# Spare 16-bit products at two places of TensorE's last stages, the loads of the first batch in another order, and the tables of a hand-set schedule rewritten, in one core's attention and FP4 feed-forward kernel

## The diff under test

Four things are changed.

1. A new job "warm" stands at steps 88 and 100 of the last batch's tables, first in its step. It makes 6 products of 128 x 512 in 16-bit form from operands that lie there anyway, into the bank `misc`; nobody reads them.
2. In the first batch SP's list is reordered: the rows of maxima of the second unit (chunk 1 of the first quad) stand ahead of the operand loads of the third and fourth quad, and the residual's first half and the next tokens ahead of those rows.
3. `W_STEP`: the third product with the values in a quad (its narrow one, 128 columns) stands at step 5 of the quad instead of 6. `EARLY`: two s tiles of the first batch are made a step earlier.
4. Some 75 numbers of the job tables are changed, mostly by one to three steps.

```diff
-    W_STEP = [3, 5, 6, 6, 10, 11, 12, 15, 16, 17, 17, 18]
+    W_STEP = [3, 5, 5, 6, 10, 11, 12, 15, 16, 17, 17, 18]
...
-        "gate": [4, 8, 17, 25, 30, 35, 41, 48], "up": [6, 14, 22, 27, 32, 37, 42, 50], "clamp": [5, 8, 17, 27, 32, 36, 44, 49],
+        "gate": [4, 8, 17, 25, 30, 35, 41, 48], "up": [6, 14, 22, 27, 32, 37, 42, 50], "clamp": [4, 8, 20, 27, 32, 36, 44, 49],
...
+    TAIL_WARM = {"warm": [88, 100]}
...
-            scratch_out(0, 3)
-            operands_in(0, 2)
-            operands_in(0, 3)
             residual_in(0, 0)
-            residual_in(0, 1)
             next_tokens_in(0)
             max_rows_in(0, 1)
+            operands_in(0, 2)
+            scratch_out(0, 3)
+            operands_in(0, 3)
+            residual_in(0, 1)
...
+                if kind == "warm":
+
+                    for _ in range(WARM):
+                        nc.tensor.matmul(to[:, :], ident16[:, :], q_part[0][:, 0:CHUNK], start=True, stop=True)
+                    return
```

More of the change, by code:

```diff
@@ L31 @@
 LEAD = 6
+WARM = 6
 FIRST_W = 2
@@ L204, in build @@
     }
     TAIL_FFN = {
-        "gate": [64, 65, 72, 72, 83, 83, 87, 91], "up": [66, 70, 73, 77, 85, 85, 87, 93], "clamp": [64, 66, 72, 72, 83, 83, 88, 93],
-        "ln": [65, 68, 73, 75, 84, 86, 88, 93], "sig": [66, 68, 73, 75, 84, 86, 88, 93], "h": [68, 70, 74, 77, 85, 86, 92, 95],
-        "amax": [68, 70, 75, 77, 85, 86, 93, 95], "hwide": [68, 70, 75, 77, 85, 86, 93, 95], "hinv": [69, 71, 75, 77, 85, 87, 93, 95],
-        "hdiv": [69, 71, 75, 78, 85, 90, 93, 95], "hexp": [69, 73, 76, 78, 85, 92, 93, 98], "hmagic": [69, 73, 76, 78, 85, 92, 93, 98],
@@ L210, in build @@
-        "hround": [69, 76, 78, 78, 88, 92, 98, 100], "ht": [74, 78, 79, 79, 89, 97, 100, 102],
+        "gate": [64, 65, 72, 72, 83, 83, 87, 93], "up": [66, 70, 73, 77, 85, 85, 87, 93], "clamp": [64, 66, 72, 72, 83, 84, 88, 93],
+        "ln": [65, 68, 73, 76, 84, 86, 88, 93], "sig": [66, 68, 73, 76, 84, 86, 88, 93], "h": [68, 70, 74, 78, 85, 86, 92, 95],
+        "amax": [69, 70, 74, 78, 85, 86, 93, 95], "hwide": [69, 70, 76, 78, 85, 86, 93, 95], "hinv": [69, 71, 76, 78, 85, 87, 93, 95],
+        "hdiv": [69, 71, 76, 78, 85, 90, 93, 95], "hexp": [69, 71, 76, 78, 85, 91, 93, 99], "hmagic": [69, 73, 76, 78, 85, 92, 93, 99],
@@ L211, in build @@
+        "hround": [69, 73, 76, 78, 85, 92, 95, 99], "ht": [74, 78, 79, 79, 88, 97, 100, 102],
     }
     TAIL_LAST = {
-        "x1t": [60, 63, 79, 81], "down": [85, 86, 98, 103],
+        "x1t": [60, 63, 79, 80], "down": [85, 86, 100, 105],
     }
     TAIL_NORM = {
-        "lnstat0": [52, 54, 76, 76], "lnmean": [54, 54, 76, 76], "lnrstd": [54, 54, 76, 76], "lnnorm": [54, 54, 79, 79], "xamax": [54, 54, 79, 79],
-        "xinv": [54, 54, 81, 81], "xdiv": [55, 56, 81, 81], "xexp": [58, 59, 81, 81], "xmagic": [59, 60, 81, 81], "xround": [59, 62, 81, 82],
+        "lnstat0": [52, 54, 77, 77], "lnmean": [54, 54, 77, 77], "lnrstd": [55, 55, 77, 77], "lnnorm": [55, 55, 79, 79], "xamax": [55, 55, 79, 79],
@@ L218, in build @@
+        "xinv": [55, 55, 81, 81], "xdiv": [55, 55, 81, 81], "xexp": [58, 58, 81, 81], "xmagic": [59, 59, 81, 81], "xround": [59, 61, 81, 82],
     }
     TAIL_NORM2 = {
-        "zstat0": [86, 87, 101, 105], "zmean": [86, 87, 114, 116], "zrstd": [88, 90, 115, 116], "znorm": [90, 92, 115, 116],
+        "zstat0": [86, 87, 101, 105], "zmean": [86, 87, 114, 115], "zrstd": [87, 90, 116, 116], "znorm": [90, 92, 119, 119],
     }
+    TAIL_WARM = {"warm": [88, 100]}
     schedule = [[[] for _ in range(BODY)] for _ in range(B + 1)]
@@ L248, in build @@
         else:
-            for table in (TAIL_FFN, TAIL_LAST, TAIL_NORM, TAIL_NORM2):
+            for table in (TAIL_FFN, TAIL_LAST, TAIL_NORM, TAIL_NORM2, TAIL_WARM):
                 for kind, steps in table.items():
@@ L253, in build @@
     order = {k: n for n, k in enumerate((
-        "out", "yn", "mt", "xt", "k", "krest", "q", "v", "x1t", "down", "ht", "up", "gate", "clamp", "ln", "sig", "h", "amax", "hwide", "hinv", "hdiv",
+        "warm", "out", "yn", "mt", "xt", "k", "krest", "q", "v", "x1t", "down", "ht", "up", "gate", "clamp", "ln", "sig", "h", "amax", "hwide", "hinv", "hdiv",
         "hexp", "hmagic", "hround", "lnstat0", "lnstat1", "lnmean", "lnrstd", "lnnorm", "xamax", "xinv", "xdiv", "xexp", "xmagic", "xround",
@@ L259, in build @@
             step.sort(key=lambda e: (order[e[0]], e[1], e[2]))
-    ON_PE = ("yn", "mt", "xt", "k", "q", "v", "x1t", "down", "ht", "up", "gate")
+    ON_PE = ("warm", "yn", "mt", "xt", "k", "q", "v", "x1t", "down", "ht", "up", "gate")
     def events_at(b, n):
```

18 lines of the change are left out of this document (9 added, 9 removed).

## The computation

```python
# x: [4, 1024, 128]; 16 heads of 8; latent width 64; feed-forward width 352
k_eff = (W_dq.T @ W_uq.T @ W_uk).reshape(16, 8, 64)
v_eff = transpose((W_uv.T @ W_o.T).reshape(64, 16, 8), (1, 0, 2))
c_kv = x @ W_dkv.T ;  q = (x @ W_dq.T @ W_uq.T).reshape(B, T, 16, 8)
attn = softmax(where(causal, einsum(q, k_eff) @ c_kv / sqrt(8), -inf))
x = layernorm(x + (attn @ c_kv) @ v_eff)              # first norm
gate, up = fp4_linear(x, w_gate), fp4_linear(x, w_up)
x = layernorm(x + fp4_linear(silu(gate) * up, w_down))  # second norm
# fp4_linear rounds both operands, in blocks of 16 along the last dim, to the grid 0 .5 1 1.5 2 3 4 6 times a scale
```

## The kernel as it stood

| what | value |
|---|---|
| median of 3 runs | 665.78 us (665.53 to 666.02) |
| the profiled execution | 664.24 us, of which its span of instructions 662.3 us |
| PE busy | 531.8 us, 80% of the span |
| DVE busy | 513.0 us, 77% |
| ACT busy | 440.0 us, 66% |
| POOL busy | 335.3 us, 51% |
| mean granted TensorE clock | 0.924 of full |
| chain that ended last | PE 34%, DVE 26%, issue 16%, POOL 14%, ACT 8%, DMA 1% |

### One profiled run, no edit

One profiled execution on the slowest core, in us unless ns is written; L12 is line 12 of the kernel. 1 busy time (PEld: TensorE's weight loads), 2 busy tenths in 40 slices (PEclk: granted clock), 3 DMA queues, 4 the chain that ended last, 5 costly groups with the idle time before them and its releaser, 6 DMA issues.

```text
span 662.3 us, 15225 instructions
## 1 busy us (share of the span) xinstructions
PE 531.8 (80%) x5866; PEld 246.0 (37%) x5866; DVE 513.0 (77%) x867; ACT 440.0 (66%) x663; POOL 335.3 (51%) x518
## 2 busy tenths in 40 slices
PE   6276789988798989989899899988978998695352
PEld 3133244333343434434344335334433353232232
DVE  1497689888878868788898778797979784638795
ACT  3322557777588888786688888885869788665230
POOL 5630013110456776655666866565676666617353
PEclk9656799999989999999999999999999999788586
DMA  3469004822120085020400571020200000000000
GB/s 84 105 161 221 27 2 88 203 48 59 35 72 19 12 182 146 1 58 18 122 18 3 113 181 46 4 72 26 66 3 20 2 3 3 0 17 17 0 17 16
DMA packets 33624, 37.97 MB, mean 57 GB/s; under 512 B 5344, under 2 KB 19616, under 8 KB 33552
## 3 DMA queue, kind: packets, MB, share of 16 engines
q1 hardware_dynamic: 33552, 37.00, 23.3%
HBM read 19.64 MB, written 16.78 MB: 55 GB/s over the span
## 4 chain that ended last, share of the span: by engine, by line
PE 34%; DVE 26%; issue 16%; POOL 14%; ACT 8%; DMA 1%; SPq 0%; POOLq 0%; DVEq 0%; ACTq 0%
DVE top L1044 13%; PE yt_ps L752 10%; PE ring L714 5%; PE ring L731 5%; PE misc L666 3%; ACT probs L904 3%; PE misc L684 3%; PE ring L698 2%; DVE hc L1165 1%; POOL hx L1466 1%; POOL hx L1464 1%; DVE top L1041 1%; PE misc L651 1%; POOL eg L1524 1%; POOL k_part L1406 1%
## 5 line engine op out<-in xcount | busy, mean ns | idle before, releaser
L1044 DVE TENSOR_REDUCE top<-ring 128x2 f32<-128x1024 f32 (+1 forms) x320 | 311.4, 1004 | 63.8 <-PE ring L698 32.6
L904 ACT ACTIVATE probs<-ring 128x1024 f32<-128x1024 f32 x288 | 291.5, 1025 | 75.0 <-PE ring L731 38.4
L752 PE MATMUL yt_ps<-probs,v_op 128*32 128x512 f32 (+3 forms) x1536 | 161.5, 509 | 2.6 <-ACT probs L904 2.6
L714 PE MATMUL ring<-k_op,q_op 56*128 56x512 f16 (+3 forms) x768 | 122.2, 343 | 29.1 <-DMA q_op<-scratch_q 13.1
L731 PE MATMUL ring<-q_op,k_op 59*128 59x512 bf16 (+3 forms) x768 | 120.5, 337 | 30.1 <-DVE top L1044 20.4
L714 PEld LDWEIGHTS ring<-k_op,q_op 56*128 56x128 bf16 x768 | 37.4, 94 | 136.8 <-issue 81.2
L731 PEld LDWEIGHTS ring<-q_op,k_op 59*128 59x128 f16 x768 | 37.2, 93 | 97.3 <-issue 47.7
L1519 POOL TENSOR_TENSOR r<-r,yq 128x128 f32<-128x128 f32 x32 | 14.9, 466 | 104.9 <-DVE yq L1087 104.9
L698 PE MATMUL ring<-ident,mask_s 64*128 64x64 bf16 x1024 | 57.1, 193 | 0.0
L698 PEld LDWEIGHTS ring<-ident,mask_s 64*128 64x128 bf16 x1024 | 45.8, 98 | 16.8 <-issue 2.4
L698 PEld LDWEIGHTS ring<-ident,mask_t 64*128 64x128 bf16 x1024 | 44.8, 96 | 15.2 <-issue 1.3
(11 more groups left out here) (197 smaller groups left out, 798.1 us busy)
## 6 DMA issues: line engine op xcount, KB each, us to landing
q_op<-scratch_q SPq DMA_DIRECT2D x30, 224.0 KB
k_op<-scratch_k SPq DMA_DIRECT2D x30, 224.0 KB
scratch_k<-k_part SPq DMA_DIRECT2D x32, 192.0 KB, 3.3
scratch_q<-q_part SPq DMA_DIRECT2D x32, 128.0 KB, 3.1
scratch_q<-q_part SPq DMA_DIRECT2D x16, 192.0 KB, 3.3
xp<-in_L_attn_x_dram SPq DMA_DIRECT2D x4, 512.0 KB, 4.3
r<-in_L_attn_x_dram SPq DMA_DIRECT2D x8, 256.0 KB, 3.0
out_dram<-z SPq DMA_DIRECT2D x6, 256.0 KB, 2.2
```

What stands on the lines that cost most here:

```text
L714: last = nc.tensor.matmul(ring[slot][:, e, at:at + n], q_op[lo:lo + ROWS, pair, i * P:(i + 1) * P], k_op[lo:lo + ROWS, pair, kc * CHUNK:kc ...
L752: last = nc.tensor.matmul(yt_ps[32 * q:32 * (q + 1), lo:CHUNK], v_op[:, j, 4 * a + q, :], probs[:, place[tile] % P_RING, q % 2, at:at + CH ...
L904: nc.scalar.activation(probs[:, n % P_RING, :, :], ring[slot("t", b * BODY + n)][:, :, :], ACT.Exp, scale=SCALE).then_inc(t_exp.sem, 1)
L1044: last = nc.vector.tensor_reduce(top[:, kc, :, p, i], ring[slot][:, :, at:at + w], AX.X, ALU.max)
```

## Measured

New time over old: 0.984, so faster.

The changed kernel takes 654.47 us (median of 4 runs, 654.28 to 656.27), the kernel before 665.65 us beside it: a ratio of 0.984, with a 95% interval of 0.982 to 0.986. The prediction said 656.1 us, between 651.5 and 661.5. The profiled execution has a span of 652.6 us where the one before had 662.3, so 9.7 us of the difference can be placed in the two traces.

A forecast was written before the change was run, and what follows sets the result against it. No engine is full; gains lie where the pacing engine idles, chiefly PE waiting for small rows behind big loads. Start 5.7, middle 0.7 and tail 3.2 sum to 9.6 us, giving 656.1 us, range 651.5 to 661.5.

The forecast's parts named there:

- rival B: Start: only part is gained, as DVE's next gap or late third-quad operands take back half of 5.4: about 659; chance 0.14.
- (e): Overlapped batches: the other table numbers shift by a step where the engine has other work: 0, give or take 1 us.
- (b): Overlapped batches: tile 2's clamp moves from step 17 to 20, behind POOL's rounding: a cost of 0.2 us in each of three.
- rival D: Overlapped batches: tile 2's clamp behind POOL's rounding delays a chain; 3.2 us per batch eats the whole gain; chance 0.04.
- (a): Second and third batch: second chunk's `xexp` and `xmagic` move behind k's copies, shortening DVE's `k_top` wait: 1.3 us gained.
- (d): Narrow value product a step earlier in 16 quads: moves PE work ahead of a t tile, nothing gained, at worst 3 us lost.
- (i): Very end: with both means first, POOL makes both roots in a row and one wait is left: 1.1 us gained.
- (j): Tail: spare products raise PE's clock for tile 7's transposes and the last down products: 0.8 us taken of 1.6 possible.
- (h): Tail: z of pair 2 no longer stands ahead of tile 7's rounding, on which the last transposes wait: 0.4 us gained.
- (f): Tail: `zstats` leaves the way of the rounding of `xq`: 0.2 us net gained.
- (g): Tail: `hexp` of tile 2 moves ahead of the clamp, into DVE's idle time there: 0.7 us gained.
- Rival A: Tail: the spare products bring nothing, the rest as forecast: 656.9 us; chance 0.18.

The follow-up runs named there:

- the second set: The changed kernel itself, run again unaltered beside three edited versions of it: 654.81 us, ratio 0.982 to the kernel before.

## Afterwards

### Why the prediction was right, and where it was not

**The start** (5.4 + 0.3 predicted). The mechanism is the one named: the same rows on an empty queue, and PE starts 4.88 us earlier. The rows were issued at 61.01 instead of 60.72. I had taken 2.9 us from issue to t tile; it was 3.07, and DVE's reduction ahead of that tile ended only at 63.31, so it couldn't have been much earlier. Over 13 traced executions with the new order of DMAs the first batch added 4.6 to 6.4 us of lead, 5.35 on average, each against the one trace of before. Alone it gave 4.67 us in the trace and 3.4 by the median (1.7 to 4.6), less than I had said in either. The difference of the two is not explained: the traced execution was the quickest of its 12, of the kernel before there is one trace, and the untraced runs may have lost what the traced ones kept. No operand load came late, so rival B doesn't hold.

**The middle** (0.7 predicted). This sum was mis-sized. Where the clock doesn't fall the tables add 0.25 and 0.26 us in the second and third batch and 2.2 in the fourth, 2.7 together; with the tables undone the median rose by 3.9. The largest gains lie under (e), where I had written 0: the steps 36 to 48 are 0.67 us shorter in the second and third batch and 1.2 in the fourth; which number of the tables makes them wasn't tried. The term (b) had the wrong place. I gave 0.2 us a batch for the clamp. It costs 1.22 at its place, of which 0.56 remains, in the second and third batch, and in the fourth it gains 0.2, so some 0.8 in all against 0.6. I had looked at DVE's wait for `h`, which hardly changed (2.84, now 2.89), and not at ACT, where the logarithm stands ahead of the next exponential. This is rival D's mechanism at a sixth of the price it needed. The term (a) had half of it: DVE's two rows on k in the second batch, first two of the changed kernel, then the second of the kernel before (its first is in the earlier trace rows):

```profile
208.16 0.69 DVE L1012 TENSOR_REDUCE k_top<-kf 128x1 f32<-128x512 f32 x1 [0.64 <-ACT kf L862]
...
212.45 0.69 DVE L1012 TENSOR_REDUCE k_top<-kf 128x1 f32<-128x512 f32 x1 [1.70 <-ACT kf L862]
```

```profile
216.64 0.68 DVE L1004 TENSOR_REDUCE k_top<-kf 128x1 f32<-128x512 f32 x1
```

The first wait fell from 1.64 to 0.64 us, as said. But `xexp` and `xmagic`, moved behind the first copy of k, now stand ahead of the second on ACT, and DVE waits 1.70 us there, where it had waited for nothing. The steps 12 to 18 are 0.41 us shorter in the second and third batch, where I had 0.63 (PE's wait at 214.03, which ended with an exponential and came ahead of the row on k, not behind it), and 0.68 in the fourth, which has no k to prepare. So how much of it is (a)'s isn't known. Term (d) is right: nothing.

**The tail** (3.2 predicted, 3.64 measured). It divides into 1.88 us from the last exponential to tile 7's transposes, 0.61 to the sum of pair 3, and 1.15 to the last scaling. (i) is right: 1.15 where I said 1.1. (j) is right in kind and too large: in the first trace the spare products brought 0.6 to 0.7 us with 0.8 said (0.3 of it in the last product, since the clock fell again as it began), but over seven traces 0.3 on average and in two of them nothing. (h) is wrong: I gave 0.4 for the sum of pair 2 and it was 0.00. The trace of the kernel before already had the sign: 0.73 us (at 647.79) for an operation that takes 0.34 elsewhere. The Trainium skill (SBUF — State Buffer, section "Who interferes with whom") says that GpSimd and a DVE operation on one tensor in a two-port mode need the same port pair, and that the later of the two "fully blocks"; a sum with one operand in PSUM doesn't need it. Which mode the rounding operation ran in no trace names. What the traces show agrees: the rounding operation ended 0.2 us behind POOL's in both orders, and the sum of 0.41 us ran beside POOL at its usual length. With spare products ahead of the down product the sum would have come later, so its move is what makes room for them; that last step is argued, not tried. (f) and (g) with all else in that stretch gave 1.88 instead of the 0.9 said, and 3.07 in the second trace, whose clock fell elsewhere; neither was tried alone, so at least 1 us of the tail has no term.

**The clock.** Rival A, that the spare products bring nothing, is not refuted by the times: without them the median was 653.55 us, with them 654.5. By the traces it is wrong in part: with them the transposes of tile 7 ran at full clock in three traces of seven, without them in none of five. This is the second part of the prediction's own doubt on (j), that the last stages would differ between executions. By the rule of the Trainium skill (TensorE: Matmul & The Clock Gate, section "Part 1: The HAM clock gate (the "warmup" mystery)") activity releases the slow clock, at a moment that varies. The traces agree with both halves: with five products in the gap just ahead it was at 1.00 in the last product in both traces that have them (0.50 without any), and with spare products at the two places alone it was 2.6 to 2.8 us from the start of the last product to the sum behind it in four traces, in three 2.5.

**The sum.** In the first trace each of the three parts came out within 0.5 us of its term (5.4 to the fourth quad of the first batch, 0.7 net from there to the last exponential, then 3.6), so 9.7 us in the traces against 9.6 said. That the middle came to 0.7 there is luck: 2.7 without clock falls, most of which the falls in that trace took. By the medians of the versions with one part alone or one part undone the start brings 3.4 us, the middle 3.9 and the tail 3.3, where I had 5.7, 0.7 and 3.2. Each of these is good to 1 or 2 us only. The total was right, then, partly because the start's term was too high and the middle's too low. The time itself, 654.47, is 1.6 us below the 656.1: the traced execution of the kernel before was 1.5 us quicker than its median and I carried that over, while that of the changed kernel lay at its median.

### What to carry to other kernels

Small transfers that an engine waits for belong ahead of large ones that nobody needs yet, and how long they take on an empty queue can be read off their siblings in the same trace. When a job is moved, read what stands behind it on every engine that waits for it, and not only the engine that shows the longest wait: here the cost was an exponential two places behind a logarithm. An operation that takes twice its usual time beside another engine's can be a sign that what stands ahead of it is hidden already; swapping the two shows it. And a gain that hangs on the clock needs more than one trace: here three of seven had it in full.

### What the runs showed that I had not expected

The clock falls at different places in executions of the same kernel, and by the traces that makes most of their difference. Of the six runs of the changed kernel in the second set, the three with a mean granted clock of 0.918 to 0.924 took 656.05 to 657.05 us and the three with 0.928 to 0.932 took 650.74 to 653.58. The changed kernel's first trace and its second, in the stretch 234 to 238 us:

```profile
234.00:238.00 4.00, 4.00 (x28) 1.76 (x28) 3.24 (x6) 2.11 (x5) 2.28 (x4) 0.57 0.95 193
```

```profile
234.00:238.00 4.00, 3.66 (x33) 1.56 (x32) 3.38 (x7) 3.62 (x6) 1.75 (x4) 1.00 0.95 219
```

At 0.57 PE is busy all 4 us, and the exponentials of the steps 22 to 30 of that batch span 18.35 us instead of 17.23: one fall of the clock cost 1.1 us. Ahead of the second batch, where PE has gaps, the same happened in the stretch 176 to 180 us, at 0.54 in the changed kernel's first trace and 1.00 in that of the DMAs' order alone:

```profile
176.00:180.00 4.00, 2.72 (x30) 1.17 (x30) 1.44 (x2) 3.35 (x4) 3.20 (x3) 0.54 0.37 110
```

```profile
176.00:180.00 4.00, 2.54 (x42) 1.11 (x42) 2.31 (x3) 3.72 (x5) 2.14 (x2) 1.00 0.47 133
```

There the way from the fourth quad to the next batch took 32.12 us against 30.52, so 1.6 us. (Before the change it took 31.70, with the clock at 0.50 from 183 to 186 us.) By these two prices, three or four such falls would be the difference between a run of 651 and one of 656 us (an estimate; those runs weren't traced), which is why the median of a few runs can't weigh an edit worth one microsecond in this kernel, and a stretch between two exponentials can.
